# State-space loop of a decoder: GpSimd takes the rotated C before the fraction, and TensorE sums the two parts of the rotated B

**Profile.** The page is one execution under the profiler, slowest core; times in us unless marked ns, Lnnn a source line. Parts: engine busy times, 40 slices in busy tenths (PEclk is TensorE's granted clock), DMA queues, the critical chain, the costliest instruction groups (busy, mean ns, idle before and its releaser), DMA issues.

```text
span 1449.5 us, 21739 instructions
## 1 busy us (share of the span) xinstructions
PE 1189.8 (82%) x7472; PEld 617.5 (43%) x7472; DVE 990.1 (68%) x1358; ACT 576.4 (40%) x969; POOL 690.9 (48%) x425
## 2 busy tenths in 40 slices
PE   6787879685566666657999989999999999999981
PEld 3576435332565656653444323333333333333340
DVE  4665464356888888874566667777777777788348
ACT  3222221146776667721222324444444444444310
POOL 1000000202877776712644517776777777776500
PEclk9786899998555555558999969999999999999985
DMA  7000000030443334302111100000000000000000
GB/s 242 1 1 1 0 1 1 0 76 13 128 103 102 103 102 115 93 0 68 51 51 51 36 11 11 12 11 11 11 11 11 17 15 11 11 0 0 1 12 25
DMA packets 33789, 55.06 MB, mean 38 GB/s; under 512 B 10266, under 2 KB 21306, under 8 KB 33732
## 3 DMA queue, kind: packets, MB, share of 16 engines
q1 hardware_dynamic: 33476, 54.26, 13.2%
q10 hardware_dynamic: 256, 0.03, 0.0%
HBM read 52.87 MB, written 1.38 MB: 37 GB/s over the span
## 4 chain that ended last, share of the span: by engine, by line
POOL 32%; issue 27%; PE 27%; DVE 10%; ACT 3%; DMA 1%; POOLq 1%; SPq 0%; ACTq 0%; DVEq 0%
POOL psm L574 7%; POOL psm L577 4%; POOL rb L516 4%; POOL rc L518 4%; PE PS L914 3%; PE PS L923 3%; PE PS L997 3%; POOL frac L510 2%; POOL kvr L564 2%; PE PS L1019 2%; PE PS L934 2%; PE PS L987 2%; POOL kvp L559 2%; POOL kvr L565 2%; DVE rt L1551 1%
## 5 line engine op out<-in xcount | busy, mean ns | idle before, releaser
L1337 ACT ACTIVATE pe<-PS 125x448 f32<-125x448 f32 x384 | 202.4, 547 | 267.7 <-PE PS L988 254.4
L1682 DVE TENSOR_REDUCE rmp<-PS 112x1 f32<-112x500 f32 x384 | 234.5, 671 | 56.6 <-PE PS L974 56.6
L574 POOL TENSOR_TENSOR psm<-pe 125x896 f32<-125x896 f32 x64 | 134.9, 2107 | 122.4 <-ACT pe L1337 121.9
L997 PE MATMUL PS<-pe,kvr 125*64 125x448 f32 x768 | 187.3, 567 | 3.2 <-ACT pe L1337 3.2
L577 POOL TENSOR_TENSOR psm<-psm,pe 125x896 f32<-125x896 f32 x64 | 133.0, 2078 | 41.8 <-ACT pe L1337 39.5
L987 PE MATMUL PS<-qb,khi 128*125 128x448 f16 x384 | 150.1, 391 | 2.2 <-DMA qb<-rmn 2.2
L853 PE MATMUL PS<-rc,rb 64*64 64x56 f32 x2048 | 63.1, 312 | 106.4 <-POOL rc L518 106.4
L988 PE MATMUL PS<-qb,klo 65*125 65x448 f16 x384 | 137.0, 357 | 0.0
L510 POOL TENSOR_TENSOR frac<-frac,turn 128x896 f32<-128x896 f32 x32 | 67.0, 2093 | 119.3 <-ACT turn L1223 119.3
L865 PE MATMUL PS<-uh,mt 128*128 128x32 f32 x512 | 115.6, 402 | 0.0
L974 PE MATMUL PS<-khi,qb 64*112 64x500 f16 x384 | 112.1, 430 | 3.6 <-DVE qb L1674 3.3
(11 more groups left out here) (294 smaller groups left out, 2134.6 us busy)
## 6 DMA issues: line engine op xcount, KB each, us to landing
frac<-time_scratch SPq DMA_DIRECT2D x64, 224.0 KB, 4.3
ab<-decay_scratch SPq DMA_DIRECT2D x64, 224.0 KB, 3.6
kvx<-in_ctx_dram SPq DMA_DIRECT2D x16, 375.0 KB
lwq<-in_Lwq_dram SPq DMA_DIRECT2D x16, 128.0 KB, 2.1
lwo<-in_Lwo_dram SPq DMA_DIRECT2D x16, 128.0 KB, 2.1
lwc<-in_Lwc_dram SPq DMA_DIRECT2D x16, 96.0 KB, 2.1
xT<-in_xT_dram SPq DMA_DIRECT2D x1, 1024.0 KB, 5.1
wg<-in_Wg_dram SPq DMA_DIRECT2D x1, 1024.0 KB, 9.2
```

Source lines behind the costliest of these rows:

```text
L574: g.tensor_tensor(psm[:, k % 2, :, :], tiles[0], tiles[1], ALU.add).then_inc(c_pa, 1)
L997: mm = pe.matmul(PS[DC * hf:DC * hf + DC, 6, 0:NT], kvr[:, slot, j, DC:2 * DC], pe3[:, (2 * j + hf) % 6, :], start=j == 0, stop=j == KT - 1)
L1337: act.activation(pe3[:, n % 6, :], PS[0:KP, 3 + n % 3, 0:NT], ACT.Exp).then_inc(c_ex, 1)
L1682: v.tensor_reduce(rmp[:, n:n + 1], PS[0:2 * T, n % 3, 0:S // 3], AX, ALU.max).then_inc(c_mr, 1)
```

**Starting point.**

| what | value |
|---|---|
| median of 3 executions | 1453.51 us (1452.47 to 1453.51) |
| profiled execution | 1451.25 us, span 1449.5 us |
| busy share of the span: PE, DVE, ACT, POOL | 82%, 68%, 40%, 48% |
| stretch 400 to 500 us: PE, DVE, ACT, POOL busy | 63.70, 84.25, 70.72, 72.61 us |
| TensorE's granted clock in that stretch | 0.50 |
| matmuls of `ssm_mix(1)` (L853) begin | 372.03 us |
| memset of `dtc` (L500), 64x1024 f32 | 0.94 us |

**Task.**

```python
def _rope(v, phi):
    v1, v2 = (v[..., 0::2], v[..., 1::2])
    c, s = (jnp.cos(phi), jnp.sin(phi))
    return jnp.stack([v1 * c - v2 * s, v1 * s + v2 * c], axis=-1).reshape(v.shape)
...
phi = jnp.cumsum(dt, axis=1)[..., None] * rope_freqs
Bh = _rope(Bh, phi)
Ch = _rope(Ch, phi)
u = xh * dt[..., None]
def step(h, inp):
    a_t, u_t, b_t, c_t = inp
    h = a_t[..., None, None] * h + u_t[..., None] * b_t[:, :, None, :]
    y = jnp.einsum('bhpn,bhn->bhp', h, c_t)
    return (h, y)
```

**Modification.** The sum `rb` is no longer formed. VectorE writes the two products of B into the halves of `rtb`, which has two slots and is zeroed as `rb` was; `ssm_mix` runs one matmul for each half and accumulates both in PSUM. The products of C go to `rtc`, with one slot as before, and GpSimd adds them to `rc`. GpSimd's order is now the inputs where due, rc of k, then the fraction of k+2. `turn` gets two slots, placed in `sq`, which is not in use there.

```diff
-        turn = sb("turn", [P, BT], where=p4)
-        rt = sb("rt", [P, 4, BT], where=p4)
-        rb = sb("rb", [P, 2, BT + 8], where=p4)
+        rtb = sb("rtb", [P, 2, 2, BT + 8], where=p4)
+        rtc = sb("rtc", [P, 2, BT], where=p4)
...
+        turn = sq[:].rearrange("p s c n -> p s (c n)")
...
-            g.memset(rb[:], 0.0).then_inc(s_c4, 1)
+            g.memset(rtb[:], 0.0).then_inc(s_c4, 1)
...
             def ssm_fraction(k):
                 g.wait_ge(m_tu, k + 1)
-                g.tensor_tensor(frac[:, k % 3, :], frac[:, k % 3, :], turn[:], ALU.subtract).then_inc(m_fr, 1)
+                g.tensor_tensor(frac[:, k % 3, :], frac[:, k % 3, :], turn[:, k % 2, :], ALU.subtract).then_inc(m_fr, 1)
 
             def ssm_rotate(k):
                 if k >= 2:
                     g.wait_ge(m_g, k - 1)
-                g.wait_ge(m_tb, k + 1)
-                g.tensor_tensor(rb[:, k % 2, 0:BT], rt[:, 0, :], rt[:, 1, :], ALU.add).then_inc(m_rb, 1)
                 g.wait_ge(m_tc, k + 1)
-                g.tensor_tensor(rc[:, k % 2, :], rt[:, 2, :], rt[:, 3, :], ALU.add).then_inc(m_rc, 1)
+                g.tensor_tensor(rc[:, k % 2, :], rtc[:, 0, :], rtc[:, 1, :], ALU.add).then_inc(m_rc, 1)
...
             for k in range(NP2):
+                if k == 1 or k % CHUNK == 2 and k // CHUNK + 1 < NP2 // CHUNK:
+                    g.wait_ge(m_fr, k + 2)
+                    ssm_inputs(0 if k == 1 else k // CHUNK + 1)
+                ssm_rotate(k)
                 if k + 2 < NP2:
                     ssm_fraction(k + 2)
-                if k == 1 or k % CHUNK == 2 and k // CHUNK + 1 < NP2 // CHUNK:
-                    g.wait_ge(m_fr, k + 3)
-                    ssm_inputs(0 if k == 1 else k // CHUNK + 1)
-                ssm_rotate(k)
...
-                pe.wait_ge(m_rb, k + 1)
+                pe.wait_ge(m_tb, k + 1)
                 pe.wait_ge(m_rc, k + 1)
                 for b in range(B):
                     i, b2 = b // 2, b % 2
-                    for h2 in range(2):
-                        rows = slice(64 * h2, 64 * h2 + 64)
-                        mm = pe.matmul(PS[64 * b2:64 * b2 + 64, 2 + h2, i * T:(i + 1) * T], rb[rows, k % 2, b * T:b * T + TP],
-                                       rc[rows, k % 2, b * T:(b + 1) * T], start=True, stop=True)
+                    for part in range(2):
+                        for h2 in range(2):
+                            rows = slice(64 * h2, 64 * h2 + 64)
+                            mm = pe.matmul(PS[64 * b2:64 * b2 + 64, 2 + h2, i * T:(i + 1) * T],
+                                           rtb[rows, k % 2, part, b * T:b * T + TP],
+                                           rc[rows, k % 2, b * T:(b + 1) * T], start=part == 0, stop=part == 1)
...
-                if k >= 1:
-                    act.wait_ge(m_fr, k)
+                if k >= 2:
+                    act.wait_ge(m_fr, k - 1)
                 own.wait()
-                own.step(act.activation(turn[:], frac[:, k % 3, :], ACT.Copy, bias=ROUND))
-                act.activation(turn[:], turn[:], ACT.Copy, bias=-ROUND).then_inc(m_tu, 1)
+                own.step(act.activation(turn[:, k % 2, :], frac[:, k % 3, :], ACT.Copy, bias=ROUND))
+                act.activation(turn[:, k % 2, :], turn[:, k % 2, :], ACT.Copy, bias=-ROUND).then_inc(m_tu, 1)
...
                 v.wait_ge(m_cos, k + 1)
-                if k >= 1:
-                    v.wait_ge(m_rb, k)
+                if k >= 2:
+                    v.wait_ge(m_g, k - 1)
                 v.scalar_tensor_tensor(halves[0], halves[4], bias[:, 0, k:k + 1], cos_t, ALU.add, ALU.mult)
                 if k >= 1:
                     v.wait_ge(m_rc, k)
```

More of the change, by code:

```diff
@@ L196, in decoder @@
         yss = sb("yss", [P, PAIRS], where=p4)
-        bsq, bst = ([rt[:, k, n * NT:(n + 1) * NT] for n in range(2)] for k in (2, 3))
+        bsq, bst = ([rtb[:, k, n, 0:NT] for n in range(2)] for k in range(2))
         zx_banks = ((6, 7),) * 4 + ((2, 3), (4, 5)) * 2
-        dts = rt[0:NH, 0:2, :].rearrange("p s (k n) -> p (s k) n", k=2)
+        dts = rtc[0:NH].rearrange("p s (k n) -> p (s k) n", k=2)
         cos_t, sin_t = (PS[:, k:k + 2, 0:NT] for k in (6, 0))
         eye_t = PS[:, 5, 0:NT]
-        gT = rt
+        turn = sq[:].rearrange("p s c n -> p s (c n)")
+        gT = rtb[:].rearrange("p s k n -> p (s k) n")
         ysq = frac
@@ L308, in decoder @@
         d_ts = sem("ssm_time_stored")
-        m_cr, m_tb, m_tc, m_rb, m_rc, m_sc = (sem("ssm_" + n) for n in ("cos_read", "tb", "tc", "rotB", "rotC", "scan"))
+        m_cr, m_tb, m_tc, m_rc, m_sc = (sem("ssm_" + n) for n in ("cos_read", "tb", "tc", "rotC", "scan"))
         m_abc = [sem(f"ssm_a_bcast_{n}") for n in range(2)]
@@ L1540, in ssm_products @@
             def ssm_products(k):
-                halves = [t.rearrange("p (s n) -> p s n", s=2) for t in [rt[:, n, :] for n in range(4)] + [bcn[:, n, :] for n in range(4)]]
+                halves = [t.rearrange("p (s n) -> p s n", s=2) for t in [rtb[:, k % 2, 0, 0:BT], rtb[:, k % 2, 1, 0:BT], rtc[:, 0, :], rtc[:, 1, :]]
+                          + [bcn[:, n, :] for n in range(4)]]
                 v.wait_ge(m_cos, k + 1)
-                if k >= 1:
-                    v.wait_ge(m_rb, k)
+                if k >= 2:
+                    v.wait_ge(m_g, k - 1)
                 v.scalar_tensor_tensor(halves[0], halves[4], bias[:, 0, k:k + 1], cos_t, ALU.add, ALU.mult)
```

**Outcome.** The edit saved 2.7% of the run time.

The changed kernel takes 1413.29 us (median of 4, 1409.69 to 1414.8) against 1452.99 us before (median of 4): ratio 0.9726, 95% interval 0.9703 to 0.9749. The profiled execution has a span of 1407.9 us against 1449.5.

What follows compares the result with a forecast made beforehand. The prediction took TensorE to bound the loop once GpSimd's wait was gone: 30 x (8.47 - 7.55) = 27.6 us saved, edges cancelling, 1453.5 - 28 = 1425. It predicted 1424 us, range 1411 to 1437.

Steps and rivals of the forecast that it cites:

- what removes GpSimd's wait: State-space loop: taking rb off GpSimd leaves 4.2 us an iteration there; a second turn removes the 4.26 us wait.
- The step of 7.55 us: State-space loop: TensorE's matmuls make about 7.5 us, ScalarE may add a little; 7.55 an iteration instead of 8.47.
- The prediction's second case: State-space loop: if the busier TensorE is granted more clock, VectorE limits at 7.2 to 7.27 us; total 1417 us.
- The edges: Around the loop, three cancelling terms: matmuls of k=1 3.6 us earlier, last mix 2 us longer, memset 1.7 us more.
- The rival: Mix on TensorE: accumulating matmuls at half rate, mix 5.9 us, iteration 9.5, total 1484 us; chance of slower 0.07.

**Why the direction and range were right and the reason was not.**

**The main cause.** GpSimd's new order gives the gain. In the kernel before, GpSimd stood at the fraction for k+2 with the sums for k behind it. The `turn` it waited for stood on ScalarE behind the copy of y, and the matmuls of that y stood on TensorE behind a mix that needed such a sum. The timeline of the kernel before has the way from one late fraction, at 461.16 us, to the next, at 478.09 (brackets: idle time and what ended it):

```profile
462.78 1.06 DVE L1570 TENSOR_TENSOR mt<-PS,dec 128x896 f32<-128x896 f32 x1
...
465.24 2.08 POOL L518 TENSOR_TENSOR rc<-rt 128x896 f32<-128x896 f32 x1
...
467.47 1.97 PE L853 MATMUL PS<-rc,rb 64*64 64x56 f32 x64 [4.90 <-POOL rc L518]
...
469.37 3.62 PE L865 MATMUL PS<-uh,mt 128*128 128x32 f32 x16
...
473.03 1.07 ACT L1250 COPY ua<-PS 64x128 f32<-64x128 f32 x4 [3.42 <-PE PS L865]
...
477.06 0.95 ACT L1223 ACTIVATE turn<-turn 128x896 f32<-128x896 f32 x1
```

The mix (L853) starts as `rc` ends, y (L865) as the mix ends, although its own `mt` had been ready since 463.84 us, and the copy as y ends. ScalarE then works almost without a pause to the end of the turn at 478.01, where GpSimd's fraction starts at last, after an idle 4.26 us and with the next sums behind it. Three steps of this circle are nothing but the order of an engine's list: y behind the mix, the turn behind the copy, the sums behind the fraction. The circle closed once in two iterations and took 16.94 us, while no engine was full (from 400 to 500 us VectorE was 84% busy and GpSimd 73%). With the sums ahead of the fraction, and nothing else changed, GpSimd waited for `turn` no more and the kernel took 1414.36 us, a ratio of 0.9747 (0.9733 to 0.9762), against 0.9726 (0.9703 to 0.9749) for the whole change; a step of the loop fell from 8.47 to 7.25 us and to 7.24 us.

**The step of the prediction that failed: what removes GpSimd's wait.** The prediction held that taking the sum of B off GpSimd and the second `turn` free the loop; it gave the order no part. With both of them and the old order the kernel took 1440.56 us, steps of 8.15 us, and GpSimd still waited for `turn`, 84.6 us in 20 waits from 372 to 560 us. With the sum kept on GpSimd and the order and second `turn` in place it took 1413.57 us. A second buffer could not help, because ScalarE was not held by the `turn` slot but by the copy of y ahead of it in its list: in the kernel before it waited 55.8 us for y from 372 to 626 us, and never for the slot. GpSimd's 2.08 us of adding were not the limit, because with the new order it kept up at 89% busy. So it is luck that the time lay in the range of 1411 to 1437 us: the reorder, which the prediction passed over, was part of the same change, and the two parts that it named give 1440.56 us without it.

**The step of 7.55 us was mis-sized; it is 7.24.** It came from TensorE: 2 x 1.97 us for 128 small matmuls and 3.62 us for the y group make about 7.5, and a little was added for ScalarE. Busy lengths include the end of the last matmul, which overlaps the next group: the 64 small matmuls are busy for 1.97 us, but y starts 1.90 us after them. Start to start, two iterations of the trace at granted clock 0.50 give 3.55 us for the y group and 3.65 us for the 128 small ones, 7.20 in all, about VectorE's own 7.18; by this sum TensorE would have kept up at the lower clock too, though no run held all 128 there. It was granted more (0.68 on average), so the y group often took 1.97 us. With the added matmuls left out the steps are 7.19 us, so doubling them costs 0.05 us a step. The prediction's second case, VectorE as the limit at 7.2 to 7.27 us and 1417 us, was the one that came. That VectorE is the limit is shown and not only read: with the added matmuls left out, and one product of 1.06 us on VectorE as well, a step fell from 7.19 to 6.29 us.

**The edges.** The start of the loop came 3.8 us closer to the stage ahead of it (3.6 forecast). The memset took 3.11 us for 1.60, 1.5 more (1.7 forecast); but the normalisation waits for it, TensorE idled 9.69 us instead of 8.18 ahead of that stage's matmuls, and the matmuls of the time step and those behind them took 1.6 us more at a lower clock. With 0.3 us that this trace was ahead at the memset, that is 2.85 us. The last mix was to cost 2 us more; instead the loop's end was 2.5 us shorter: at a granted clock of 1.00 the 128 matmuls of the last mix took 2.06 us to the next start, where the 64 had taken 1.90 at 0.50, and the last two y groups took 4.34 us instead of 7.03. These three come to -3.5 us where 0 was forecast. The last 810 us, which the change doesn't touch, are 1.2 us shorter, for which no run gives a reason.

**The rival.** Two accumulating matmuls in the same quadrant were to run at half the rate, 5.9 us for a mix and 1484 us. At the same granted clock of 0.50 the 128 took 3.65 us from start to start, 1.9 times the 1.90 us of 64: no penalty. In the kernel's list a matmul of the other row half stands between the two, so this doesn't show what two directly behind each other would cost.

**What the other two parts are worth.** The second `turn`, added to the order, took 1414.36 to 1413.57 us, within the intervals. The traces of the whole change, with B unsummed too, and of the order alone differ by 3.4 us in span: 2.9 us gained ahead of the loop, 2.5 at its end and 1.1 behind it, 0.2 in the loop, 3.4 lost at the start with the larger memset. The intervals of these two ratios overlap as well, so the difference is not shown as a gain.

**What to carry to other kernels.**

Where engines that take their lists in order wait for each other in a fixed rhythm and none is full, follow one wait round until it comes back to its engine, and mark the steps that are there only because one instruction stands behind another; moving such an instruction can be worth more than moving its work to another engine or giving it a buffer. The Trainium skill's page "Perfetto Trace Analysis", section "Identifying the Most-Contended Engine", takes the engine with the highest occupancy as the one to improve first; here that was VectorE at 84%. Less work on VectorE was measured only after the circle was broken, at 99%, and there it paid; what it would have given before, no run shows. Its section "Optimization Strategy" asks at each gap which semaphore ends it. Asked of one engine after the other, this goes round the circle, and the trace agrees: in the loop of the kernel before, from 372 to 626 us, VectorE waited 37.4 us for GpSimd's sums, GpSimd 55.4 us for `turn`, ScalarE 55.8 us for y, and TensorE 94.2 us for `rc`. One of these waits alone misleads: the prediction took GpSimd's wait for `turn` by itself and answered it with a buffer.

Before crediting a change of three parts, undo each: here one part gave nearly all (1414.36 us, against 1413.29 for the three), and it was the one that moved no work.

**What the runs showed of the hardware.**

TensorE's two groups run at different clock levels in the same iteration. Windows of the changed kernel, each one group (start and end, length, then busy time and count of PE, PEld, DVE, ACT and POOL, granted clock, DMA share, GB/s; PEld is TensorE's weight load):

```profile
404.98:408.53 3.55, 3.55 (x21) 3.48 (x22) 3.55 (x5) 3.43 (x5) 3.30 (x2) 0.50 0.36 100
408.54:412.18 3.64, 3.64 (x129) 3.54 (x129) 3.64 (x5) 2.32 (x3) 0.85 (x1) 0.50 0.74 169
412.18:414.20 2.02, 2.02 (x18) 1.92 (x17) 2.02 (x3) 0.00 (x0) 2.02 (x2) 0.95 0.00 0
414.20:416.30 2.10, 2.10 (x130) 2.04 (x129) 2.10 (x3) 2.00 (x6) 1.26 (x1) 1.00 0.82 213
...
385.45:388.86 3.41, 3.41 (x129) 3.35 (x129) 3.41 (x4) 3.26 (x5) 1.26 (x1) 0.55 0.93 229
388.86:390.80 1.94, 1.94 (x22) 1.86 (x16) 1.94 (x3) 1.91 (x3) 1.03 (x1) 1.00 0.36 84
```

From 404.98 to 416.30 TensorE runs through: the y group takes 3.55 us and the mix 3.64 at 0.50 (1.2 GHz), and the next of each take 2.02 and 2.10 us at 0.95 and 1.00 (2.4 GHz). In the common iteration, from 385.45, TensorE has just waited 1.65 us for `mt`; the mix runs at 0.55, and the y group behind it at 1.00. So the added matmuls run mostly at the lower level, and y behind them at the higher. With the added matmuls left out the granted clock stays at 0.50 in the loop and the y group takes 3.62 us.

At 1.00 the 128 small matmuls start about 16 ns apart (2.10 us / 128), at 0.50 about 28 ns (3.64 us / 128). The Trainium skill's page "TensorE: Matmul & The Clock Gate", section "Wait — 56ns, not 53.3ns?", has start to start never below about 25 ns however small the matmul. The trace differs for these matmuls, which go to two row halves and two column halves of the array, a case that this section does not speak of; for it the measurement decides.

A longer idle of TensorE went with slower matmuls behind it. The matmuls of the normalisation and of the time step behind the memset, before (idle 8.18 us ahead) and after (9.69 us):

```profile
283.07:287.99 4.92, 4.92 (x8) 2.18 (x8) 0.80 (x1) 2.85 (x3) 0.00 (x0) 0.66 0.00 0
291.42:293.11 1.69, 1.69 (x5) 0.51 (x5) 1.69 (x1) 0.00 (x0) 0.00 (x0) 1.00 0.00 0
```

```profile
284.28:290.14 5.86, 5.86 (x8) 2.49 (x8) 1.74 (x1) 2.86 (x3) 0.00 (x0) 0.55 0.00 0
292.63:295.56 2.93, 2.93 (x5) 0.69 (x5) 2.90 (x2) 0.00 (x0) 0.00 (x0) 0.55 0.00 0
```

The same matmuls were granted 0.55 instead of 0.66 and 1.00. The longer first group cost nothing, since the second starts 8.35 us behind its start in both traces; the second takes 1.24 us more to the next start and the eight matmuls behind it 0.41. All five kernels with the larger memset idled 9.68 or 9.69 us and took 2.91 to 3.22 us for the second group; the three with the smaller one idled 8.18 us and took 1.69.
